# A convolution block on one core: image 0's residual added by TensorE in PSUM, its low parts split by DVE, later residuals loaded in mid-image

## The chip, the cores and the metric

The kernel runs on 1 core of a Trainium2 chip. The metric is the time on the device in microseconds; of several runs the median counts. The engines are TensorE (PE; its weight loads stand apart as PEld), VectorE (DVE), ScalarE (ACT), GpSimd (POOL), and SyncE (SP), which issues almost all DMAs.

## The reference

Input x is 4 images of 128 channels and 96 x 96 pixels, fp32. Two layers, each on a group normalisation of what came before:

```
x = x + L0(gn(x))    # window attention + local convs, axial pooling, depthwise 8x8, batch norm, pointwise 1x1
x = x + L1(gn(x))    # 3x3: first 64 channels with a kernel made of their mean, last 64 static; then a 1x1 fusion
```

The change touches the end of the first layer (the pointwise 1x1 and its residual) and the loads of that residual, x itself.

## The kernel before, in words

All products are made in fp16 with fp32 sums in PSUM: each operand is split in a high part (rounded to fp16) and a low part (the rest), and three products hi*hi, hi*lo, lo*hi are added. There are four stages: preparation of the weights, attention, depthwise convolution, and the **last stage**, from 2168 us on, which is the subject. The stage before it writes the depthwise result to `dw_d` in HBM and loads the residual of image 0, called x(0) here, into `xr[0]` (L1260).

In the last stage each image b goes through:

- **First layer of the image.** 24 groups of 384 pixels, in four quarters (q) of six groups, each quarter in two **halves** (e = 0, 1) of three groups. A half has one buffer `d_in[e]`: SP loads it from `dw_d` (`load_d`, `load_next`, L1483), ACT rounds it to `d_hi[e]` (`split_hi`, L1622), the rest goes to `d_lo[e]`, TensorE multiplies with the pointwise weights into `ps_w[j % 2]` (`pointwise`, L1564, six matmuls: three products for two halves of the output channels), ACT scales the sum and adds the bias into `add[j % 2]` (`pointwise_out`, L1629), DVE adds `add` into the residual `xr[p % 3]` (L1719) and takes its statistics (`taken`, L1715). SP loads the next data of a buffer when its low part is written (`f_dlo`).
- **Normalisation.** After 24 groups DVE makes mean and variance, TensorE averages them over the channel groups (`moments`), DVE and ACT make the coefficients. Then eight pieces of 12 rows are normalised and split (`norm_hi`, `norm_lo`), and SP moves each to `z`, four DMAs a piece (`place`, L1504). ACT may write a piece when the piece two before it has landed (`f_z`).
- **Convolution and fusion.** For each of 24 groups 36 matmuls (`convolve`, L1586), a split of the sum (`branches_hi` on ACT, `branches_lo` on DVE), six matmuls of the fusion (`fuse`, L1597), output with bias to one of three buffers `o_sb` (`fused_out`, L1643), the residual added (`second_layer`, L1733) and stored (`store`, L1510).

Image 0's first layer stands alone at the stage's start, and only there POOL, not DVE, makes the low parts (L1545). The first layers of images 1 to 3 run beside the convolutions of the image before: in groups 6 to 17 (`beside`), two groups of the next image for each. The order on every engine is written out by hand and each engine works in order. On SP: the depthwise loads of image 0, x(1), the first three pieces of z, x(2), and then for each group of each image the depthwise load, the piece, the store; x(3) behind image 1. `xr` has three buffers, so x(3) takes that of x(0). Before group 6 of an image DVE waits for the next image's residual.

The lines that set the order on SP:

```
load_x(1)
for k in range(3):
    place(0, k)
load_x(2)
for b in range(B):
    for n in range(GROUPS):
        if (now := beside(b, n)) and n % 3 < 2:
            load_next(b + 1, now[0], n % 3)
        if now := rows_split(b, n):
            place(*now)
        if b or n:
            store(GROUPS * b + n - 1)
    if b == 1:
        load_x(3)
```

Of the kernel before, what the change touches and what calls it, by code (L numbers as in the profile page):

```python
# [21 lines left out]
F32 = mybir.dt.float32  # L22
# [6 lines left out]
P = 128  # L29
# [48 lines left out]
def build(nc, x, w_qkv, w_local1, bn1_s, bn1_b, w_local2, bn2_s, bn2_b, bands, bnp_s, bnp_b, w_pw,  # L78
          bias_t, bias_n, w_kernel, b_kernel, w_k, b_k, w_static, b_static, w_fuse, b_fuse,
          ident_d, eyes_d, mask_d, negmask_d, pick_d, grp_d, vpool_d, flip_d, out):  # L80
    with ExitStack() as top:
# [1313 lines left out]
        with ExitStack() as ctx:  # L1395
# [11 lines left out]
            ZR = H // PIECES  # L1407
            norm = tile(ctx, "norm", [P, ZR * W], F32)
            zs_hi = [tile(ctx, f"zs_hi{i}", [P, ZR, WP], F16) for i in range(2)]
            zs_lo = [tile(ctx, f"zs_lo{i}", [P, ZR, WP], F16) for i in range(2)]  # L1410
# [12 lines left out]
            f_d = [sem(f"depthwise_loaded{i}") for i in range(2)]  # L1423
            f_zero = sem("finish_borders_zeroed")
            BORDERS = 2 + 4
            f_dhi = sem("depthwise_hi_split")
# [49 lines left out]
            def _(sp):  # L1476
# [42 lines left out]
                for k in range(3):  # L1519
                    place(0, k)  # L1520
                load_x(2)
                for b in range(B):
                    for n in range(GROUPS):
                        if (now := beside(b, n)) and n % 3 < 2:
                            load_next(b + 1, now[0], n % 3)
                        if now := rows_split(b, n):
                            place(*now)
                        if b or n:
                            store(GROUPS * b + n - 1)
                    if b == 1:  # L1530
                        load_x(3)
                store(B * GROUPS - 1)
# [3 lines left out]
            @block.gpsimd  # L1536
            def _(pool):
                for row in (0, HP - 1):
                    pool.memset(z[:, :, row], 0.0).then_inc(f_zero, 1)
                for part in (*zs_hi, *zs_lo):  # L1540
                    pool.memset(ap(part, ZR * WP, 0, P, 0, [[WP, ZR], [WP - 1, 2]]), 0.0).then_inc(f_zero, 1)
                for q in range(TQ):
                    for e in range(2):
                        pool.wait_ge(f_dhi, 2 * q + e + 1)
                        pool.tensor_tensor(d_lo[e][:], d_in[e][:].rearrange("p a b -> p (a b)"), d_hi[e][:],  # L1545
                                           ALU.subtract).then_inc(f_dlo, 1)
                pool.wait_ge(f_zero, BORDERS)

            @block.tensor
            def _(pe):  # L1550
                halves = (slice(0, PIX), slice(PIX, P))

                def pointwise(p, q, j):
# [8 lines left out]
                    for i, (w, d) in enumerate(((wpw_hi, d_hi), (wpw_hi, d_lo), (wpw_lo, d_hi))):  # L1562
                        for half in halves:
                            mm = pe.matmul(ps_w[j % 2][half, 0:GN], w[:, half], d[e][:, s], start=(i == 0), stop=(i == 2))  # L1564
                    mm.then_inc(f_pw, 1)
# [24 lines left out]
                def fuse(m):  # L1590
# [7 lines left out]
                    mm.then_inc(f_cv, 1)  # L1598

                for q in range(TQ):  # L1600
                    for j in range(6):
# [15 lines left out]
            def _(act):  # L1617
# [6 lines left out]
                def pointwise_out(p, q, j):  # L1624
                    n = GROUPS * p + 6 * q + j
                    act.wait_ge(f_pw, n + 1)
                    if past(n - 1):
                        act.wait_ge(f_x1, n - 1)
                    act.activation(add[j % 2][:].rearrange("p (r g k) -> p r g k", r=H // BR, k=PH),  # L1629
# [63 lines left out]
            def _(dve):  # L1693
# [13 lines left out]
                def first_layer(p, q, groups):  # L1707
# [5 lines left out]
                    def taken(j):  # L1713
                        dve.wait_ge(f_x1, GROUPS * p + 6 * q + j + 1)
                        dve.bn_stats(stats[:, q * 6 + j, :], x1(j)).then_inc(f_bn, 1)  # L1715

                    for j in groups:
                        dve.wait_ge(f_add, GROUPS * p + 6 * q + j + 1)
# [59 lines left out]

                dve.wait_ge(f_x[0], 16)
                for q in range(TQ):  # L1780
                    first_layer(0, q, range(6))
                moments(0)
# [103 lines left out]
```

## Time and profile before

| | |
|---|---|
| median of 3 runs | 2631.2 us (2627.17 to 2634.74) |
| the profiled execution | 2633.95 us, its span 2632.2 us |
| mean granted TensorE clock | 0.973 of full speed |
| busy over the span | PE 90%, DVE 79%, ACT 62%, POOL 42% |
| residual loads `xr<-in_x` | 4, of 4608 KB, median 17.7 us from issue to landing |
| moves `z<-zs_hi`, `z<-zs_lo` | 64 each, of 147 KB, median 2.6 and 2.9 us |

All rows come from one profiled execution. Times in the timeline count from the span's start. A timeline row is: start, duration, engine, line, operation, output<-inputs, shape, count, and in brackets the idle time of the engine before it with what ended it. "SPq" is SP issuing a DMA; its duration is that of the issue, and the time to landing stands in the tile views. PEclk is the granted clock as a share of 2.4 GHz; 0.50 is 1.2 GHz.

### The profile page before, as it was taken

The numbers are of one execution on the slowest core, as the hardware profiler recorded it, in microseconds if no ns is written. First come the engines' busy times: TensorE is split into PE (matmuls) and PEld (weight loads), VectorE is DVE, ScalarE is ACT, GpSimd is POOL, SyncE is SP. The second block draws the span as 40 slices with busy tenths as digits, with TensorE's granted clock in tenths as the row PEclk, the third lists the DMA queues.
The fourth block names the chain that finished last, engine by engine and source line by source line (L and its number), as shares of the span: only waits on it lengthen the run. The fifth ranks groups of instructions, "written<-read, shape, count | busy, mean of one in ns | idle before, by whom it ended". The sixth has DMA issues, their size and how long they took to land. (4 is left out here: it accounts for less than half of the span.)

```text
span 2632.2 us, 77634 instructions
## 1 busy us (share of the span) xinstructions
PE 2373.8 (90%) x31302; PEld 1440.1 (55%) x31302; DVE 2070.0 (79%) x3776; ACT 1643.9 (62%) x3047; POOL 1105.6 (42%) x1169
## 2 busy tenths in 40 slices
PE   0279999999999999999999999997799975899899
PEld 0145555555555555555555555554466652566576
DVE  4768888888888888888888888886688857778673
ACT  1147766666667766666666766665688854555453
POOL 1225666666666666666666666665000002000000
PEclk9989999999999999999999999998899996999899
DMA  6224554455445555455444554454999967654742
GB/s 254 80 51 104 120 119 110 108 120 120 105 110 116 119 117 111 109 120 120 106 108 114 120 119 111 110 110 97 243 276 273 270 220 216 180 152 118 214 127 78
DMA packets 268389, 366.86 MB, mean 139 GB/s; under 512 B 175424, under 2 KB 226496, under 8 KB 266496
## 3 DMA queue, kind: packets, MB, share of 16 engines
q1 hardware_dynamic: 263472, 359.42, 53.8%
q8 instruction: 249, 4.08, 0.7%
q10 hardware_dynamic: 4560, 2.48, 0.5%
q14 instruction: 108, 0.88, 0.1%
HBM read 141.20 MB, written 78.64 MB: 84 GB/s over the span
## 5 line engine op out<-in xcount | busy, mean ns | idle before, releaser
L1008 POOL TENSOR_TENSOR p_lo<-p,p_hi 128x512 f16<-128x512 f32 x576 | 682.3, 1185 | 628.2 <-ACT p_hi L926 536.8
L925 ACT ACTIVATE p<-ps 128x512 f32<-128x512 f32 x576 | 343.9, 597 | 136.8 <-PE ps L804 130.9
L1087 DVE TENSOR_REDUCE mx<-ps 128x8 f32<-128x512 f32 x576 | 387.7, 687 | 19.3 <-PE ps L773 10.4
L926 ACT ACTIVATE p_hi<-ps 128x512 f16<-128x512 f32 x576 | 341.0, 592 | 0.0
L1586 PE MATMUL ps_y<-z,wd_hi 128*64 128x384 f16 x864 | 285.9, 331 | 11.1 <-DMA z<-zs_lo 11.1
L710 PE MATMUL ps_l<-slab_hi,wl_hi 128*128 128x384 f16 x864 | 287.9, 333 | 2.3
L712 PE MATMUL ps_l<-slab_hi,wl_lo 128*128 128x384 f16 x864 | 287.1, 332 | 0.0
L711 PE MATMUL ps_l<-slab_lo,wl_hi 128*128 128x384 f16 x864 | 287.0, 332 | 0.0
L1586 PE MATMUL ps_y<-z,ws_hi 128*64 128x384 f16 x864 | 286.0, 331 | 0.0
L1586 PE MATMUL ps_y<-z,wd_lo 128*64 128x384 f16 x864 | 285.7, 331 | 0.0
L1586 PE MATMUL ps_y<-z,ws_lo 128*64 128x384 f16 x864 | 285.5, 331 | 0.0
L820 PEld LDWEIGHTS ps_o<-v_hi,p_hi 128*128 128x128 f16 x2304 | 186.4, 96 | 159.4 <-issue 88.4
L796 PE MATMUL ps<-shift,pick 128*64 128x512 f16 x1152 | 232.9, 401 | 18.4 <-DVE mx L1087 16.4
L820 PE MATMUL ps_o<-v_hi,p_hi 128*128 128x36 f16 x2304 | 239.2, 181 | 3.3 <-POOL p_lo L1008 3.3
L1063 DVE TENSOR_TENSOR v_lo<-ps_p,v_hi 64x192 f16<-64x192 f32 x384 | 143.5, 374 | 122.2 <-ACT v_hi L915 116.5
L821 PE MATMUL ps_o<-v_lo,p_hi 128*128 128x36 f16 x2304 | 232.3, 178 | 0.0
L822 PE MATMUL ps_o<-v_hi,p_lo 128*128 128x36 f16 x2304 | 232.2, 178 | 0.0
L800 PE MATMUL ps<-qblk,kz_hi 128*64 128x256 f16 x2304 | 222.6, 273 | 0.0
L804 PE MATMUL ps<-qblk,kz_lo 128*64 128x256 f16 x2304 | 222.6, 273 | 0.0
L773 PE MATMUL ps<-kblk,q 128*64 128x512 f16 x1152 | 205.1, 381 | 3.3 <-DVE mx L1087 3.3
L915 ACT ACTIVATE v_hi<-ps_p 64x192 f16<-64x192 f32 x384 | 139.5, 363 | 100.7 <-PE ps_p L734 98.5
L1076 DVE TENSOR_SCALAR qblk<-q_st,mask 128x768 f16<-128x768 f16 x384 | 190.3, 536 | 0.0
(208 smaller groups left out, 6412.6 us busy)
## 6 DMA issues: line engine op xcount, KB each, us to landing
qblk<-qblk SPq DMA_DIRECT2D x192, 384.0 KB, 5.2
attn_d<-o_t SPq DMA_DIRECT2D x48, 416.0 KB, 5.9
rest_d<-rest SPq DMA_DIRECT2D x48, 416.0 KB, 6.0
o_in<-attn_d SPq DMA_DIRECT2D x32, 624.0 KB, 8.8
r_in<-rest_d SPq DMA_DIRECT2D x32, 624.0 KB, 10.3
x_rows<-in_x SPq DMA_DIRECT2D x39, 480.0 KB, 6.2
xb<-in_x SPq DMA_DIRECT2D x8, 2304.0 KB, 17.4
kz_hi<-k_hi SPq DMA_DIRECT2D x192, 96.0 KB, 2.9
```

The lines of the kernel that those rows point to most:

```text
L710: pe.matmul(out, w_hi, m_hi, start=start, stop=False)
L711: pe.matmul(out, w_hi, m_lo, start=False, stop=False)
L712: return pe.matmul(out, w_lo, m_hi, start=False, stop=stop)
L796: pe.matmul(ps_2[w % 2][PIX * hh:PIX * hh + PIX, :], pick[:, w, :], shift[s % 2][hh][:], start=True, stop=False)
L820: pe.matmul(out, p_hi[slot][:, two], v_hi[k][:, w, v], start=True, stop=False)
L821: pe.matmul(out, p_hi[slot][:, two], v_lo[k][:, w, v], start=False, stop=False)
L822: mm = pe.matmul(out, p_lo[slot][:, two], v_hi[k][:, w, v], start=False, stop=True)
L925: act.activation(p32[w % SLOTS][:], ps_2[w % 2][:], ACT.Exp)
L926: act.activation(p_hi[w % SLOTS][:], ps_2[w % 2][:], ACT.Exp).then_inc(s_exp, 1)
L1008: pool.tensor_tensor(p_lo[w % SLOTS][:], p32[w % SLOTS][:], p_hi[w % SLOTS][:], ALU.subtract).then_inc(s_plo, 1)
L1087: dve.tensor_reduce(mx[:, w * HALF:(w + 1) * HALF], ps_1[w % 2][:].rearrange("p (h j) -> p h j", h=HALF), AX.X, ALU.max).then_inc(s_max, 1)
L1586: mm = pe.matmul(out_, w[:, j, :], rows_, start=(j == 0 and i == 0), stop=(j == TAPS - 1 and i == 1))
```

## The change

1. In image 0's first layer TensorE adds the residual in PSUM: behind the three products of a group come two fp32 matmuls, 256 times the identity (`scaled`, written once by DVE) times the group's rows of `xr[0]`, since the sums in PSUM are 256 times too large. The rows are read in image order and scattered to the order of the groups' pixels. ACT then writes the finished sum straight into `xr[0]`; `add` and DVE's addition fall away for image 0.
2. In image 0 DVE, not POOL, makes the low parts. Its order is: subtraction for half 0, for half 1, statistics of half 0, subtraction for half 2, statistics of half 1, and so on.
3. x(2) and x(3) are issued behind the store that stands in group 8 of images 0 and 1. x(1) keeps its place.
4. The semaphore `f_x1` counts from image 1 on.

```diff
-                load_x(2)
                 for b in range(B):
                     for n in range(GROUPS):
...
                             store(GROUPS * b + n - 1)
-                    if b == 1:
-                        load_x(3)
+                        if n == 8 and b < 2:
+                            load_x(b + 2)
@@ gpsimd
-                for q in range(TQ):
-                    for e in range(2):
-                        pool.wait_ge(f_dhi, 2 * q + e + 1)
-                        pool.tensor_tensor(d_lo[e][:], d_in[e][:].rearrange("p a b -> p (a b)"), d_hi[e][:],
-                                           ALU.subtract).then_inc(f_dlo, 1)
@@ tensor, pointwise
-                            mm = pe.matmul(ps_w[j % 2][half, 0:GN], w[:, half], d[e][:, s], start=(i == 0), stop=(i == 2))
+                            mm = pe.matmul(ps_w[j % 2][half, 0:GN], w[:, half], d[e][:, s], start=(i == 0),
+                                           stop=(i == 2 and p > 0))
+                    if p == 0:
+                        rows_ = xr[0][:].rearrange("p (r o) -> p r o", r=H // BR)[:, :, (6 * q + j) * W:(6 * q + j + 1) * W]
+                        for half in halves:
+                            mm = pe.matmul(ps_w[j % 2][half, 0:GN].rearrange("p (k r g) -> p r g k", k=PH, r=H // BR),
+                                           scaled[:, half], rows_.rearrange("p r (g k) -> p r g k", k=PH),
+                                           start=False, stop=True)
                     mm.then_inc(f_pw, 1)
@@ scalar, pointwise_out
+                    if p == 0:
+                        rows_ = xr[0][:].rearrange("p (r o) -> p r o", r=H // BR)[:, :, (6 * q + j) * W:(6 * q + j + 1) * W]
+                        act.activation(rows_.rearrange("p r (g k) -> p r g k", k=PH),
+                                       ps_w[j % 2][:, 0:GN].rearrange("p (k r g) -> p r g k", k=PH, r=H // BR),
+                                       ACT.Identity, bias=vec(BPW), scale=UNSCALE).then_inc(f_add, 1)
+                        return
@@ vector, first_layer
+                    if p == 0:
+                        for j in groups:
+                            dve.wait_ge(f_add, 6 * q + j + 1)
+                            taken(j)
+                        return
@@ vector, main
-                dve.wait_ge(f_x[0], 16)
+                dve.tensor_scalar(scaled[:], ident[:], WSCALE, None, ALU.mult).then_inc(f_scaled, 1)
+                split_lo(0, 0, 0)
                 for q in range(TQ):
-                    first_layer(0, q, range(6))
+                    split_lo(0, q, 1)
+                    first_layer(0, q, range(3))
+                    if q + 1 < TQ:
+                        split_lo(0, q + 1, 0)
+                    first_layer(0, q, range(3, 6))
```

How rows move, at three places. SP at the start of image 0's convolutions, before (`xr2` receives x(2); `zs_hi0`, `zs_lo0` and `zs_hi1`, `zs_lo1` are the two buffers of normalised pieces):

```order
-L1504 DMA z<-zs_hi0 64x1176
-L1504 DMA z<-zs_lo0 64x1176
-L1478 DMA xr2<-in_x 128x9216
-L1504 DMA z<-zs_hi1 64x1176
-L1504 DMA z<-zs_lo1 64x1176
```

The load stands there between the third piece of z and the fourth. SP in image 0 with the change, from the store in group 6 to the load in group 12 (`d_in0`, `d_in1` are the buffers of the two halves, `out_0` the output):

```order
+L1485 DMA d_in1<-dw_d 128x12x96
+L1512 DMA out_0<-o_sb0 128x384
+L1512 DMA out_0<-o_sb1 128x384
+L1480 DMA xr2<-in_x 128x9216
+L1485 DMA d_in0<-dw_d 128x12x96
+L1512 DMA out_0<-o_sb2 128x384
+L1485 DMA d_in1<-dw_d 128x12x96
```

The load has moved behind five more pieces of z, eight stores and two depthwise loads; behind it now stand the depthwise loads of the third quarter (groups 9 and 10 issue them) and the stores of groups 8 and later. It is the same in image 1 with `xr0`.

TensorE at the start of the stage with the change, the first two groups (`x2` are the two halves of the output channels):

```order
L1560 MATMUL ps_w0<-d_hi0,wpw_hi 64x384 x2
L1560 MATMUL ps_w0<-d_lo0,wpw_hi 64x384 x2
L1560 MATMUL ps_w0<-d_hi0,wpw_lo 64x384 x2
L1565 MATMUL ps_w0<-xr0,scaled 64x96x4 x2
L1560 MATMUL ps_w1<-d_hi0,wpw_hi 64x384 x2
L1560 MATMUL ps_w1<-d_lo0,wpw_hi 64x384 x2
L1560 MATMUL ps_w1<-d_hi0,wpw_lo 64x384 x2
L1565 MATMUL ps_w1<-xr0,scaled 64x96x4 x2
```

The two rows with `scaled` are new, one in each of the 24 groups; the others are as before.

DVE at the same place with the change (`stats2` are the statistics, three groups to a row):

```order
+L1796 TENSOR_SCALAR scaled<-ident 128x128
+L1715 TENSOR_TENSOR d_lo0<-d_in0,d_hi0 128x1152
+L1715 TENSOR_TENSOR d_lo1<-d_in1,d_hi1 128x1152
+L1727 BN_STATS stats2<-xr0 128x6 x3
+L1715 TENSOR_TENSOR d_lo0<-d_in0,d_hi0 128x1152
+L1727 BN_STATS stats2<-xr0 128x6 x3
+L1715 TENSOR_TENSOR d_lo1<-d_in1,d_hi1 128x1152
```

The subtractions have come to DVE, each one behind the statistics of the half two before it and ahead of those of the half just before it; the rows `xr0<-xr0,add` are gone.

## Rows read from the trace of the kernel before

**Rows 1.** Timeline of TensorE (PE): fusions and one product, images 0 to 2.
```profile
2237.69 0.34 PE L1597 MATMUL ps_c<-f_hi,wf_hi 128*64 128x384 f16 x2
2241.12 0.34 PE L1597 MATMUL ps_c<-f_hi,wf_hi 128*64 128x384 f16 x2
...
2253.75 0.53 PE L1597 MATMUL ps_c<-f_hi,wf_hi 128*64 128x384 f16 x2 [9.01 <-DVE f_lo L1727]
2259.61 0.33 PE L1597 MATMUL ps_c<-f_hi,wf_hi 128*64 128x384 f16 x2
...
2352.74 0.35 PE L1597 MATMUL ps_c<-f_hi,wf_hi 128*64 128x384 f16 x2 [0.72 <-DVE f_lo L1727]
...
2361.88 0.35 PE L1564 MATMUL ps_w<-d_hi,wpw_hi 128*64 128x384 f16 x2 [1.06 <-DVE d_lo L1704]
...
2446.80 0.33 PE L1597 MATMUL ps_c<-f_hi,wf_hi 128*64 128x384 f16 x2
...
2462.97 0.53 PE L1597 MATMUL ps_c<-f_hi,wf_hi 128*64 128x384 f16 x2 [12.57 <-DVE f_lo L1727]
2468.34 0.33 PE L1597 MATMUL ps_c<-f_hi,wf_hi 128*64 128x384 f16 x2
```

**Rows 2.** Timeline of SP: issue of the residual loads x(1) and x(2).
```profile
2207.70 0.75 SPq L1478 DMA_DIRECT2D xr<-in_x  x1
...
2230.69 0.59 SPq L1478 DMA_DIRECT2D xr<-in_x  x1
```

**Rows 3.** Tile views, to landing: x(1); z behind x(2); z ahead; store behind x(0).
```profile
DMA to landing us min/median/max: 15.1/15.1/15.1
...
DMA to landing us min/median/max: 11.2/11.5/13.8
...
DMA to landing us min/median/max: 2.3/2.6/2.7
...
DMA to landing us min/median/max: 18.2/18.2/18.2
```

**Rows 4.** Timeline of the first layer of image 0 and its first convolution.
```profile
2176.48 0.53 PE L1564 MATMUL ps_w<-d_hi,wpw_hi 128*64 128x384 f16 x2 [12.86 <-POOL d_lo L1545]
...
2204.91 2.37 POOL L1545 TENSOR_TENSOR d_lo<-d_in,d_hi 128x1152 f16<-128x1152 f32 x1 [2.22 <-ACT d_hi L1622]
...
2210.59 0.58 ACT L1629 ACTIVATE add<-ps_w,vecs 128x384 f32<-128x384 f32 x1 [0.38 <-PE ps_w L1564]
...
2225.48 0.50 PE L1586 MATMUL ps_y<-z,wd_hi 128*64 128x384 f16 x1 [11.15 <-DMA z<-zs_lo]
```

**Rows 5.** Windows: length, busy (count) PE PEld DVE ACT POOL, PEclk, DMA share, GB/s.
```profile
2153.00:2154.00 1.00, 0.00 (x0) 0.00 (x0) 0.09 (x1) 1.00 (x2) 0.00 (x0) 0.50 0.00 0
...
2175.00:2180.00 5.00, 3.52 (x22) 1.74 (x24) 1.51 (x3) 2.66 (x4) 3.75 (x2) 0.50 0.46 120
```

**Rows 6.** Tile view of d_lo: duration in ns, min/median/max, of DVE's subtraction.
```profile
L1704 DVE TENSOR_TENSOR d_lo<-d_in,d_hi x24: 1339/1343/1359, 2262.0 to 2515.8; 128x1152 f16<-128x1152 f32 x24
```

**Rows 7.** Timeline of the attention stage: fp32 matmuls with 64 columns.
```profile
1003.03 0.57 PE L831 MATMUL ps<-ident,o_n 128*64 128x64 f32 x12
```

**Rows 8.** The line of these fp32 matmuls: duration in ns, min/median/max.
```profile
L831 PE MATMUL ps<-ident,o_n x2304: 222/222/369, 185.4 to 1833.7; 128*64 128x64 f32 x192
```

**Rows 9.** Chain of waits: start, us, what; pointwise products of image 1's third quarter.
```profile
2290.41 1.17 PE ps_w L1564 x12
...
2295.01 0.97 PE ps_w L1564 x12
```

**Rows 10.** DMA issues on the page: count, KB each, median us to landing.
```profile
d_in<-dw_d SPq DMA_DIRECT2D x32, 576.0 KB, 4.4
```

**Rows 11.** Timelines of SP and ScalarE in the middle of image 0.
```profile
2269.36 4.74 SPq L1510 DMA_DIRECT2D out<-o_sb  x2
...
2287.48 1.15 ACT L1622 ACTIVATE d_hi<-d_in 128x1152 f16<-128x1152 f32 x1
```

**Rows 12.** Timeline of PE in the stage before, behind the load x(0).
```profile
2155.32 0.56 PE L1298 MATMUL ps_d<-m_hi,taps_hi 128*96 128x384 f16 x1 [5.32 <-DVE taps_lo L1373]
```

More of the change, by code:

```diff
@@ L1408, in build @@
             norm = tile(ctx, "norm", [P, ZR * W], F32)
+            scaled = tile(ctx, "scaled", [P, P], F32)
             zs_hi = [tile(ctx, f"zs_hi{i}", [P, ZR, WP], F16) for i in range(2)]
@@ L1424, in build @@
             f_zero = sem("finish_borders_zeroed")
+            f_scaled = sem("scaled_identity_written")
             BORDERS = 2 + 4
@@ L1598, in fuse @@
                     mm.then_inc(f_cv, 1)
+                pe.wait_ge(f_x[0], 16)
+                pe.wait_ge(f_scaled, 1)
                 for q in range(TQ):
@@ L1626, in pointwise_out @@
                     act.wait_ge(f_pw, n + 1)
-                    if past(n - 1):
-                        act.wait_ge(f_x1, n - 1)
+                    if p == 0:
[4 more added lines that the diff above has]
+                        return
+                    if n > GROUPS + 1:
+                        act.wait_ge(f_x1, n - 1 - GROUPS)
                     act.activation(add[j % 2][:].rearrange("p (r g k) -> p r g k", r=H // BR, k=PH),
@@ L1713, in taken @@
                     def taken(j):
-                        dve.wait_ge(f_x1, GROUPS * p + 6 * q + j + 1)
+                        if p:
+                            dve.wait_ge(f_x1, GROUPS * (p - 1) + 6 * q + j + 1)
                         dve.bn_stats(stats[:, q * 6 + j, :], x1(j)).then_inc(f_bn, 1)
+                    if p == 0:
[3 more added lines that the diff above has]
+                        return
                     for j in groups:
```

## The prediction

> **What bounds the kernel now.** On the page TensorE is busy for nine tenths of the span, so I looked for the places of the last stage where it is not: first the 5 us windows, then TensorE's timeline with the idle time ahead of each row, then the queue of SyncE (SP) at the same moments, then the landing times by tile. From fusion to fusion an undisturbed step lasts 2241.12 - 2237.69 = 3.43 us. In image 0 two steps, 2241.12 to 2259.61, last 18.49 us, 11.6 more than 6.86; 9.01 of it is idle before 2253.75, the rest mostly half clock after it. In image 2 two steps, 2446.80 to 2468.34, last 21.54 us, 14.7 too many, with 12.57 idle. Image 1 has nothing of that size at the same place: 0.72 and 1.06 us [rows 1]. What images 0 and 2 have in common is a residual load ahead of the stall: x(2) is issued at 2230.69 [rows 2], x(3) at the end of image 1. The z pieces that SP issues behind x(2) need 11.2 to 13.8 us to land, those ahead of it 2.3 to 2.7 [rows 3]. With x(1) it is the same: issued at 2207.70 [rows 2], and the first convolution, which waits for z, starts 17.8 us later at 2225.48 [rows 4]. So a 4.6 MB load holds whatever stands behind it on SP's queue until some 18 us after its issue. Ahead of all this stands image 0's first layer, 2176 to 2211: POOL takes 2.37 us for one subtraction, TensorE starts behind the first of them after 12.86 us without work [rows 4], and its granted clock is 0.50 there [rows 5], the 1.2 GHz level.
>
> **Part 1, the first layer of image 0.** I count it in halves of three groups, eight in all. Removed: 8 POOL subtractions and 24 DVE adds. Added: 8 DVE subtractions of 1.34 us [rows 6] and, per group, two fp32 matmuls (the identity times 256, once for each 64-column half), each of two instructions. No row shows an fp32 matmul of 384 columns. The nearest has 64: twelve instructions within 0.57 us [rows 7], the last alone 0.22 [rows 8], so eleven steps of 32 ns. A group adds four such instructions with six times the columns: 4 x 6 x 32 = 0.77 us. Below, as two fp16 passes that overlap, it would be 0.32 us; above, with nothing of the two halves overlapping, 1.54. I take 0.77, since that row has the same two halves in the same order. A group costs 0.97 / 2 = 0.49 us now at full clock [rows 9], so 1.26 with it, and 2.5 at half clock.
>
> TensorE starts 2.37 - 1.34 = 1.03 us earlier, at 2175.45. Fed without a break I let it reach 2.4 GHz 3.5 us later, about where the window at 0.50 ends [rows 5]; the first three groups are then done at 2181.0. After that a half takes 3 x 1.26 = 3.8 us, if nothing else is longer. ScalarE has a split of 1.15 and three outputs of 0.58 [rows 4], DVE 1.34 and three statistics, estimated at an output's 0.58: both about 3.0. One buffer's ring (load 4.4 [rows 10], split 1.15, subtraction 1.34, some 0.3 of waits) makes 7.2 us for two halves. Both fit, so TensorE is the bound. Six halves end at 2181.0 + 5 x 3.8 = 2200.0. The last subtraction stands behind the statistics of the sixth half, so it ends 0.8 + 1.15 + 1.34 = 3.3 us later, 2203.3, against 2204.91 + 2.37 = 2207.28 now [rows 4]. x(1) is issued right after it, and the convolutions start 17.8 us after x(1): **-4.0 us**. The adds that leave the end of the chain buy nothing more, as z still waits for x(1). With 0.32 us for the fp32 part the buffers' ring bounds (3.6 a half): about -6. With 1.54 (6.1 a half, first half done at 2183): 2183 + 30.5 + 3.3 = 2216.8, that is +9.5.
>
> **Part 2, the loads leave the starts of images 0 and 2.** The chain of splits and z pieces stays there, as in image 1, which waits 0.72 + 1.06 = 1.8 us [rows 1]; say 2. Image 0: 11.6 - 2 = **-9.6**. Image 2: 14.7 - 2 = **-12.7**.
>
> **Part 3, the loads arrive in the middle of images 0 and 1.** SP issues the load after two stores that end at 2269.36 + 4.74 = 2274.10 [rows 11]. Behind it on SP come the depthwise loads for the third quarter and the stores of later groups. The quarter's first load is ready today when ScalarE wants it at 2287.48 [rows 11]; behind the residual it lands near 2274.1 + 17.8 = 2291.9. Then come the split 1.15, the subtraction 1.34 and 0.15 of signals: 2294.5, against 2290.41 now [rows 9]. ScalarE works in order, so the conversion of the branch sums and the fused output queue behind that split, and TensorE stands at its first pointwise matmul: 4.1 us idle. Nothing hides it, because TensorE is full there. The trace holds the very case: x(0), loaded in the stage before, kept a store issued behind it for 18.2 us [rows 3], and TensorE then sat idle for 5.32 us and began again with 0.56 us for 384 columns [rows 12], the granted clock being down at 0.50 by 2153 [rows 5]. So I add what half clock cost after the stall in image 0, 2259.61 - 2253.75 - 3.43 = 2.4 us [rows 1]. Each load: +6.5, both **+13.0**. Below, if the quarter's load lands with the residual itself (15.1 us for x(1) [rows 3]), it is 1.4 us each without loss of clock; if it isn't held at all, nothing. Above, a little later than the 18.2 behind x(0), 8 to 9 each.
>
> **Sum:** -4.0 - 9.6 - 12.7 + 13.0 = -13.3 us. The profiled execution took 2633.95 us (span 2632.2); it lies 2.75 above the median of the runs, 2631.2. A change of 0.3% (7.9 us) is about what can be told from none. From the median: **2618 us**.
>
> **Rivals.**
> *The load in mid-image is hidden.* If the packets of the depthwise loads pass between those of the residual, part 3 is 0 to 2.8: -26.3 to -23.5, 2605 to 2608 us. For it: a quarter's load is small, 576 KB [rows 10]. Against it: the landing times of [rows 3]. The Trainium skill, page "DMA: Bandwidth & Descriptors", section "Issuing engines are not separate DMA queues", says that DMAs of several issuing engines interleave; its section "Queues, rings and completion order" says that on each DMA engine the descriptors of one queue are consumed in ring order. By the first, part 3 would be near nothing, by the second it stands as I have it; all these DMAs are SP's own, and the trace agrees with the second (13.8 us against 2.6). Chance 0.16.
> *The fp32 matmuls do not overlap.* Then part 1 is +9.5 and the sum +0.2: 2631 us, no change. For it: an fp32 form with 384 columns and a scattered PSUM destination is nowhere in the trace. Against: the 32 ns of [rows 7, 8]. Chance 0.13.
> *The clock never rises in the first layer* (the other side). At half clock a group is 2.5 us: 24 end at 2235.5. The first convolution follows some 12 us after (14.9 now, from 2210.59 to 2225.48 [rows 4], with the residual in its way), at 2247.5: part 1 is +22.0, the sum +12.7, 2644 us. Place: TensorE's queue in image 0's first layer. It decides from an average group of about 2.1 us on, where the convolutions start 9 us later than now and all of the gain is gone. For it: the clock stood at 0.50 there [rows 5]. Against: TensorE waited there for POOL and ScalarE, and now has work without a break. Chance 0.07.
> *The change does not do what it says*: if the stalls in images 0 and 2 come from the chain of splits and not from the loads, part 2 is nothing and the sum +9.0, 2640 us. Against: image 1 runs the same chain without them [rows 1]. Chance 0.04.
>
> **Chances.** My forecast has 0.60, within 2612 to 2626 by the bounds of parts 1 and 3. The range 2605 to 2628 adds the hidden load and leaves out the other three. Faster by over 0.3% (under 2623.3): 0.54 of the forecast's 0.60, and 0.16, make 0.70. Within 0.3%: 0.06 of the forecast, the 0.13, and 0.01 of the last two: 0.20. Slower: 0.10.
>
> **What would show it.** Right: no POOL row in the first layer; groups of about 1.26 us at full clock; x(1) issued near 2204; no idle of 9 us or more ahead of a fusion in images 0 and 2; two new idle times of about 4 us on TensorE before a pointwise matmul, at the third quarter of images 0 and 1, each with windows at 0.50 behind it. Wrong: convolutions that start after 2225; no wait of ScalarE for d_in in mid-image; z landing times over 10 us in image 2 with no residual load beside them.

## The result and the profile after

The changed kernel takes **2612.3 us** (2610.84 to 2614.07, 4 runs) against 2630.95 of the kernel before beside it (2627.17 to 2634.74, 4 runs): ratio 0.9929, 95% interval 0.9912 to 0.9947, 18.6 us faster. The forecast was 2618, 13.3 us faster, within 2605 to 2628; 2612.3 lies at the lower end of the 2612 to 2626 that it gave its own mechanism. The profiled execution took 2614.07 us, its span 2612.3 and its mean granted clock 0.982, against 2633.95, 2632.2 and 0.973 before.

The timeline of TensorE after, from the first pointwise product of the first layer:

```profile
2172.80 0.53 PE L1560 MATMUL ps_w<-d_hi,wpw_hi 128*64 128x384 f16 x2 [11.78 <-DVE d_lo L1715]
...
2178.88 0.34 PE L1560 MATMUL ps_w<-d_hi,wpw_hi 128*64 128x384 f16 x2
...
2179.36 0.82 PE L1565 MATMUL ps_w<-xr,scaled 128*64 128x384 f32 x4
2180.01 0.34 PE L1560 MATMUL ps_w<-d_hi,wpw_hi 128*64 128x384 f16 x2
...
2218.08 0.50 PE L1589 MATMUL ps_y<-z,wd_hi 128*64 128x384 f16 x1 [11.70 <-DMA z<-zs_lo]
...
2276.09 0.53 PE L1560 MATMUL ps_w<-d_hi,wpw_hi 128*64 128x384 f16 x2 [4.43 <-DVE d_lo L1715]
...
2379.02 0.35 PE L1560 MATMUL ps_w<-d_hi,wpw_hi 128*64 128x384 f16 x2 [4.45 <-DVE d_lo L1715]
```

The first row answers to that of [rows 4]: TensorE now waits 11.78 us, for VectorE, and no POOL row is left in the first layer. A group of it lasts 2180.01 - 2178.88 = 1.13 us, of which the fp32 part, four instructions in one row, takes 0.65 until the next group starts (its last 0.17 of 0.82 lies beside that group). The first convolution waits 11.70 us for z. In images 0 and 2 no fusion waits for 9 us or more, as two did in [rows 1]; in their place stand two pointwise products that wait for 4.43 and 4.45 us. The queue of SP and ScalarE around it, and the landing times of the residual loads:

```profile
2200.20 0.75 SPq L1480 DMA_DIRECT2D xr<-in_x  x1
...
2255.41 0.43 SPq L1480 DMA_DIRECT2D xr<-in_x  x1
2258.20 0.38 SPq L1485 DMA_DIRECT2D d_in<-dw_d  x1
2259.46 9.10 SPq L1512 DMA_DIRECT2D out<-o_sb  x1
...
2273.48 1.16 ACT L1627 ACTIVATE d_hi<-d_in 128x1152 f16<-128x1152 f32 x1 [4.63 <-DMA d_in<-dw_d]
```

```profile
DMA to landing us min/median/max: 15.0/16.0/16.0
```

x(1) is issued at 2200.20 and the first convolution starts 17.88 us later. x(2) is issued at 2255.41; the depthwise load issued behind it at 2258.20 is what ScalarE waits 4.63 us for, until 2273.48, 18.1 us after x(2)'s issue. The store behind it holds SP for 9.10 us in the issue alone. The clock, in windows with the columns of [rows 5]:

```profile
2175.00:2180.00 5.00, 5.00 (x32) 2.78 (x30) 1.41 (x3) 2.07 (x4) 0.00 (x0) 0.68 0.76 184
2180.00:2185.00 5.00, 5.00 (x46) 2.50 (x44) 3.83 (x6) 3.99 (x7) 0.00 (x0) 1.00 0.35 95
2275.00:2280.00 5.00, 3.91 (x26) 2.22 (x28) 3.65 (x7) 2.70 (x5) 0.00 (x0) 0.50 0.60 154
...
2380.00:2385.00 5.00, 5.00 (x46) 3.02 (x44) 3.31 (x5) 2.11 (x4) 0.00 (x0) 0.70 0.58 157
```

A mean of 0.68 from 2175 to 2180 and 1.00 behind it, with one rise between, puts TensorE at 2.4 GHz from about 2178.2 on (0.32 of 0.50 of 5 us at 1.2 GHz), 5.4 us after its first product; its first three groups take 2178.88 - 2172.80 = 6.08 us. Behind the mid-image wait the window stands at 0.50, and behind the second at 0.70.

Where the 19.9 us between the two profiled executions went is read by stretches of the last stage. The start of that stage moves from one execution to the next for reasons ahead of it, where the kernels are alike: its first split is at 2172.82 us before and 2170.10 after, and anywhere from 2169.36 to 2176.00 in the profiles below. So the table counts from the first split to the first fusion, then from image to image (first fusion to first fusion; image 3 with the rest to the end of the span), in us. The last columns are the median of the timed runs and its ratio to the kernel before, measured beside it.

| kernel | to 1st fusion | image 0 | image 1 | image 2 | image 3 | stage | median | ratio, 95% |
|---|---|---|---|---|---|---|---|---|
| before | 61.44 | 107.29 | 98.37 | 110.36 | 81.92 | 459.38 | 2630.95 | |
| after | 56.08 | 103.28 | 102.38 | 98.99 | 81.47 | 442.20 | 2612.32 | 0.9929 (0.9912-0.9947) |
| loads_only | 61.37 | 103.30 | 103.54 | 97.82 | 81.96 | 447.99 | 2620.42 | 0.9955 (0.9941-0.9969) |
| layer_only | 56.02 | 107.15 | 96.81 | 111.39 | 82.12 | 453.49 | 2627.50 | 0.9985 (0.9976-0.9994) |
| slices | 55.66 | 96.24 | 98.51 | 97.79 | 81.97 | 430.17 | 2605.71 | 0.9901 (0.9888-0.9915) |
| act_queue | 55.85 | 99.87 | 101.56 | 99.16 | 81.70 | 438.14 | 2611.14 | 0.9926 (0.9912-0.9939) |
| split_alone | 56.05 | 100.21 | 102.58 | 97.40 | 82.06 | 438.30 | 2614.50 | 0.9935 (0.9922-0.9949) |
| psum_alone | 58.93 | 102.79 | 102.01 | 99.08 | 82.03 | 444.84 | 2617.93 | 0.9944 (0.9929-0.9959) |
| fp32_twice | 68.09 | 101.41 | 102.43 | 97.21 | 82.09 | 451.23 | 2626.10 | 0.9979 (0.9970-0.9988) |
| x1_slices | 52.49 | 109.26 | 98.86 | 100.74 | 81.97 | 443.32 | 2616.39 | 0.9942 (0.9929-0.9954) |
| after_again | 56.20 | 102.28 | 102.93 | 99.22 | 81.63 | 442.26 | 2615.43 | 0.9935 (0.9922-0.9949) |
| x1_early | 52.07 | 102.41 | 99.78 | 99.08 | 82.13 | 435.47 | 2607.96 | 0.9907 (0.9894-0.9921) |
| x1_first | 54.92 | 96.47 | 99.58 | 97.99 | 81.80 | 430.76 | 2605.55 | 0.9899 (0.9885-0.9912) |
| x1_early_dve | 54.64 | 100.55 | 101.27 | 98.77 | 81.24 | 436.47 | 2609.53 | 0.9914 (0.9900-0.9927) |

Of the 19.9 us, 17.2 are the stage's: -5.4 ahead of the first fusion, -4.0 in image 0, +4.0 in image 1, -11.4 in image 2, -0.4 after it. The other 2.7 lie ahead of the stage, in work that the change doesn't touch.

### The profile page after: what moved, and what is told of

Read it like the earlier page. It is cut to its first block and busy times, and to the rows that moved or that the text cites. A ratio compares the mean times of both kernels' runs of the same rounds, so it can differ in the third digit from the quotient of the medians.

```text
span 2612.3 us, 77779 instructions
## 1 busy us (share of the span) xinstructions
PE 2374.6 (91%) x31398; PEld 1443.9 (55%) x31398; DVE 2059.3 (79%) x3761; ACT 1645.4 (63%) x3047; POOL 1087.6 (42%) x1161
## 5 line engine op out<-in xcount | busy, mean ns | idle before, releaser
L796 PE MATMUL ps<-shift,pick 128*64 128x512 f16 x1152 | 232.1, 400 | 18.5 <-DVE mx L1087 16.3
```

The source lines that it names most:

```text
L796: pe.matmul(ps_2[w % 2][PIX * hh:PIX * hh + PIX, :], pick[:, w, :], shift[s % 2][hh][:], start=True, stop=False)
```

## Experiments

**Which part is worth what.** loads_only is the kernel before with the loads moved and nothing else; layer_only is the changed kernel with the loads put back.

```
loads_only, to before.py           layer_only, to after.py
-                load_x(2)         +                load_x(2)
+  if n == 8 and b < 2:            -  if n == 8 and b < 2:
+      load_x(b + 2)               -      load_x(b + 2)
-  if b == 1:                      +  if b == 1:
-      load_x(3)                   +      load_x(3)
```

> The kernel before with only the residual loads of images 2 and 3 moved to the middle of images 0 and 1; the first layer stays as before, with GpSimd's subtraction and VectorE's addition. Theory (three separate terms: 4.7 us from the first layer, some 24 us from the starts of the images, 12.7 us given back in mid-image): -11.4 us against the kernel before, 2617 to 2622 us; the idle of 9 us and more ahead of a fusion is gone and two idle times of 4.4 us on TensorE stand in front of a pointwise matmul of images 1 and 2. Rival A (the gain is the first layer's, with GpSimd out of it): within 2 us of the kernel before, 2629 to 2633. Rival B (the stalls at the images' starts came from the chain of splits, not from the loads): the 9 us stalls stay, and the time is above the kernel before by the 12.7 us of mid-image, 2640 to 2645.

> The changed kernel with the residual loads of images 2 and 3 put back to the starts of images 0 and 2: only the first layer of image 0 differs from the kernel before. Theory: -4.7 us against the kernel before, 2624 to 2628 us; x(1) issued some 34.6 us after the stage's first depthwise load (as in the changed kernel), the stalls of 9 us and more at the starts of images 0 and 2 back, no idle of 4 us in mid-image. Rival A (the gain is all the first layer's): 2611 to 2614. Rival B (what the first layer wins is lost again in image 0's first wait, since the residual loads run on the same queue): 2629 to 2633.

loads_only: 2620.4 us, the stage 11.4 shorter, as the theory had it. Its timelines show the first layer as it was, GpSimd's subtraction among it, and TensorE's two new waits:

```profile
2189.77 2.37 POOL L1544 TENSOR_TENSOR d_lo<-d_in,d_hi 128x1152 f16<-128x1152 f32 x1 [2.22 <-ACT d_hi L1621]
...
2190.20 2.35 DVE L1718 TENSOR_TENSOR xr<-xr,add 128x384 f32<-128x384 f32 x1 [0.37 <-ACT add L1628]
...
2192.95 0.53 DVE L1718 TENSOR_TENSOR xr<-xr,add 128x384 f32<-128x384 f32 x1
...
2282.08 0.53 PE L1563 MATMUL ps_w<-d_hi,wpw_hi 128*64 128x384 f16 x2 [3.54 <-DVE d_lo L1703]
...
2386.79 0.43 PE L1563 MATMUL ps_w<-d_hi,wpw_hi 128*64 128x384 f16 x2 [3.80 <-DVE d_lo L1703]
```

The two waits are 3.54 and 3.80 us, 0.6 to 0.9 short of the 4.4 expected. The chain of splits without the loads gives no stall of 9 us, so rival B is out, and a first layer left as it was takes nothing of the 11.4, so rival A is. The same rows hold something that the prediction had not used: one addition of VectorE takes 2.35 us beside GpSimd's 2.37, and 0.53 without it.

layer_only: 2627.5 us, within the 2624 to 2628 of its theory, the stage 5.9 shorter, and both stalls are back on TensorE's timeline:

```profile
2247.40 0.53 PE L1601 MATMUL ps_c<-f_hi,wf_hi 128*64 128x384 f16 x2 [9.49 <-DVE f_lo L1745]
...
2455.58 0.53 PE L1601 MATMUL ps_c<-f_hi,wf_hi 128*64 128x384 f16 x2 [13.71 <-DVE f_lo L1745]
```

In the stage the two parts add up: -11.4 and -5.9 make -17.3, against -17.2 with both. By the medians they are -10.8 and -3.7, together -14.5 against -18.6; the intervals of the ratios are too wide to tell these apart.

**What in the load costs: its bytes, its place in the queue, or the queue.** slices cuts each of the two loads into 24, one behind the store of each group; act_queue leaves the load whole and issues it from ScalarE.

```
slices
+  def load_slice(b, n):
+      s = slice(n * GN, (n + 1) * GN)
+      sp.dma_start(xr[b % 3][:, s], x[b]...[:, s]).then_inc(f_x[b % 3], 16)
-  if n == 8 and b < 2:
-      load_x(b + 2)
+  if b < 2:
+      load_slice(b + 2, n)
act_queue (in ScalarE's loop, behind split_hi; the lines on SP removed)
+  if n == 9 and b < 2:
+      if b: act.wait_ge(f_o, GROUPS * b)      # x(0)'s buffer is free
+      load_x(b + 2)
```

> The changed kernel with each residual load of images 2 and 3 cut into 24 slices of 384 columns (196 KB), one issued behind the store of each group of the image before the previous one: the same bytes, and no DMA has more than one slice ahead of it. Theory (it is the place behind 4.6 MB in SP's queue that costs): both mid-image idles of 4.4 us go and the half-clock windows behind them too, -12 us against the changed kernel, 2598 to 2603 us; SP's issue of a store no longer takes 9 us. Rival (it is the bytes that cost, in whatever order, because the 16 DMA engines are short in the middle of an image): the idle is spread into many short waits for d_lo, the time stays at 2608 to 2614 us.

> The changed kernel with the residual loads of images 2 and 3 issued by ScalarE, in group 9 of images 0 and 1, in one piece as before, so that they run on ScalarE's queue and not on SP's. Theory (order within one queue): the depthwise load issued 2.8 us behind it shares the engines and lands in 5 to 9 us in place of 15.3; it is needed some 13 us after its issue, so both idles of 4.4 us go: 2598 to 2604 us. Rival (a DMA engine works its requests off in the order in which they come, from whatever queue): the depthwise load still lands 15 us or more after its issue, the two idles stay, 2610 to 2614 us. A third way: the queues share, the residual takes longer than 18 us, and a store or an image's rows wait instead: 2604 to 2610 us.

slices: 2605.7 us, the stage 430.17, which is 12.0 shorter than the changed kernel's, as expected in the profiled execution. By the ratios it is 7 to 9 us faster than the changed kernel (0.9901 against 0.9929, and 0.9935 when that was run again), and the median lies 2.7 above the range that was given. Ahead of image 0's products one wait of 0.36 us is left, and the window that stood at 0.50 stands at 1.00:

```profile
2245.49 0.35 PE L1564 MATMUL ps_w<-d_hi,wpw_hi 128*64 128x384 f16 x2 [0.36 <-DVE d_lo L1719]
```

```profile
2275.00:2280.00 5.00, 5.00 (x66) 3.53 (x62) 4.88 (x9) 2.28 (x5) 0.00 (x0) 1.00 0.79 218
```

The same bytes cost next to nothing when nothing has to wait behind 4.6 MB of them: the rival falls.

act_queue: 2611.1 us, no different from the changed kernel (its stage is 4.1 us shorter in the profiled execution, as is that of split_alone below, which has the loads on SP's queue). The timelines of ScalarE, SP and TensorE, then the landing times of the residual and of SP's depthwise loads there:

```profile
2253.83 0.34 ACTq L1622 DMA_DIRECT2D xr<-in_x  x1
...
2257.13 0.38 SPq L1485 DMA_DIRECT2D d_in<-dw_d  x1
2258.38 8.12 SPq L1512 DMA_DIRECT2D out<-o_sb  x1
...
2269.57 0.58 ACT L1655 ACTIVATE o_sb<-ps_c,vecs 128x384 f32<-128x384 f32 x1 [3.35 <-DMA out<-o_sb]
...
2273.93 0.35 PE L1558 MATMUL ps_w<-d_hi,wpw_hi 128*64 128x384 f16 x2 [3.34 <-DVE d_lo L1720]
```

```profile
DMA to landing us min/median/max: 15.3/15.4/15.4
...
DMA to landing us min/median/max: 4.2/7.1/14.1
```

The depthwise load (issued 2257.13, on SP's queue) still took 14.1 us, against 15.3 in the changed kernel, the store behind it still held SP for 8.12 us in its issue, and TensorE still waited 3.34. ScalarE now stood first at its wait for a store, 3.35 us; the depthwise load landed as that work was done (0.17 us of wait for it, at 2271.26), so either of the two would have held it. The theory's landing of 5 to 9 us fell, and the time is in the rival's range. But the rival's reason, that an engine works off requests in the order in which they come, isn't what the packets show. Here is the DMA view of the changed kernel from 2258 to 2267 us and of act_queue from 2256 to 2267, both while the residual loads (q1 is SP's queue, q10 ScalarE's):

```profile
DMA packets 103, 3.78 MB, mean 420 GB/s; under 512 B 0, under 2 KB 0, under 8 KB 0
...
DMA packets 229, 4.28 MB, mean 389 GB/s; under 512 B 3, under 2 KB 117, under 8 KB 117
...
q10 hardware_dynamic: 113, 4.09, 87.2%
q1 hardware_dynamic: 115, 0.18, 4.2%
```

In the changed kernel only the residual's packets move. In act_queue the two queues move nearly the same number of packets, 113 and 115, but 4.09 MB against 0.18, and take 87.2% of the DMA engines' time against 4.2%. A packet of the residual is 36 KB, one partition's row; SP's are 1.5 KB, those of the store that stands ahead of the depthwise load. The depthwise load's own packets are of 384 B (`d_in` has rows of 96 fp32): only 3 under 512 B move in these 11 us, and 3166 in the 6 us behind them. So the load stood behind a store on its own queue, and that queue got one small packet for each large one. The Trainium skill, page "DMA: Bandwidth & Descriptors", section "Queues, rings and completion order", has each DMA engine take turns between the queues that have work, a packet at a time. The trace agrees (113 to 115). Had the queues shared by bytes, the load, 4.4 us alone [rows 10], would have needed about twice that, an estimate of 9 us. A residual on ScalarE's queue with small packets was not tried.

**Which half of the first layer's edit counts.** Both of these have the loads in mid-image, as loads_only (neither half) and the changed kernel (both).

```
split_alone, to loads_only: the low parts by VectorE, the residual added by VectorE
-  for q in range(TQ): for e in range(2): pool.tensor_tensor(d_lo[e]...)
+  split_lo(0, 0, 0)
+  for q in range(TQ):
+      split_lo(0, q, 1); first_layer(0, q, range(3))
+      if q + 1 < TQ: split_lo(0, q + 1, 0)
+      first_layer(0, q, range(3, 6))
psum_alone, to after.py: the reverse of it, the residual in PSUM
```

> The kernel with only the loads moved (first layer as before), and in the first layer only the subtraction of the low parts taken from GpSimd to VectorE; the residual is still added by VectorE. To be read as the time from the first split to the first fusion: 61.4 us with neither part of the first layer's edit, 56.1 with both. Before, one addition of each half took 2.35 us in place of 0.54 while GpSimd subtracted. Theory: VectorE then has 1.36 + 3 x 0.93 = 4.2 us a half against 4.58, and TensorE starts 1.0 us earlier: 57.0 to 58.5 us, so 3 to 4 of the 5.3 us. Rival A (the two parts add up, each worth about half): 58.5 to 59.5. Rival B (nothing without the residual's move, since VectorE becomes the bound): 60.5 to 62.

> The changed kernel with only the subtraction of the first layer's low parts given back to GpSimd; the residual still enters by the fp32 matmuls. Theory: TensorE starts 1.0 us later, and a half is bounded by the chain of ScalarE's split 1.16, GpSimd's 2.37 and the group that waits for it, about what TensorE needs (3.53 us): 57.0 to 58.5 us from the first split to the first fusion, so it too keeps 3 to 4 of the 5.3 us. Rival A (parts add up): 58.5 to 59.5. Rival B (GpSimd's subtraction was the whole cost): 60.5 to 62.

split_alone needs 56.05 us to its first fusion: all of the gain, more than theory and rivals had. psum_alone needs 58.93, over its theory and within rival A's range; but parts of 5.3 and 2.4 us don't add up to 5.3, so rival A is out. Rows of split_alone (VectorE, SP, TensorE), then GpSimd in psum_alone:

```profile
2196.50 1.34 DVE L1698 TENSOR_TENSOR d_lo<-d_in,d_hi 128x1152 f16<-128x1152 f32 x1
2197.76 1.02 DVE L1713 TENSOR_TENSOR xr<-xr,add 128x384 f32<-128x384 f32 x2
...
2200.56 1.34 DVE L1698 TENSOR_TENSOR d_lo<-d_in,d_hi 128x1152 f16<-128x1152 f32 x1
...
2206.38 0.75 SPq L1478 DMA_DIRECT2D xr<-in_x  x1
...
2224.07 0.50 PE L1580 MATMUL ps_y<-z,wd_hi 128*64 128x384 f16 x1 [10.81 <-DMA z<-zs_lo]
```

```profile
2187.09 2.37 POOL L1546 TENSOR_TENSOR d_lo<-d_in,d_hi 128x1152 f16<-128x1152 f32 x1 [1.16 <-ACT d_hi L1632]
2191.42 2.37 POOL L1546 TENSOR_TENSOR d_lo<-d_in,d_hi 128x1152 f16<-128x1152 f32 x1 [1.96 <-ACT d_hi L1632]
2195.03 2.37 POOL L1546 TENSOR_TENSOR d_lo<-d_in,d_hi 128x1152 f16<-128x1152 f32 x1 [1.24 <-ACT d_hi L1632]
```

With the split on VectorE a half lasts 2200.56 - 2196.50 = 4.06 us, VectorE full, two additions in 1.02 where one took 2.35. That the residual in PSUM makes halves of 3.53 buys next to nothing here: x(1) is issued 30.38 us after the first split, and 30.10 with it, since its first three groups, mostly at half clock, pay more for the fp32 matmuls (6.08 us against 2.90 without them) than those of full clock. The stage of split_alone is even 3.9 us shorter than the changed kernel's, as its two mid-image waits were 3.24 and 3.29 us in that execution; by the ratios (0.9935 against 0.9929) the two kernels are alike. From x(1) on both wait the same: 2224.07 - 2206.38 = 17.69 us. In all ten profiles where x(1) is loaded whole, the first convolution starts 17.7 to 18.7 us after its issue. In psum_alone GpSimd's starts stand 4.33 and 3.61 us apart by turns, as it waits for ScalarE's split 1.16 to 1.96 us: the chain is the bound, and one half in two is longer than I took it for.

The Trainium skill, page "SBUF — State Buffer", section "Who interferes with whom", says that an instruction of VectorE with two inputs in SBUF contends with one of GpSimd that reads SBUF. The rows of loads_only agree (2.35 us against 0.53).

**Is TensorE the bound of the first layer.** fp32_twice issues each pair of fp32 matmuls twice, on half the weights.

```
+  for last in (False, True):
       for half in halves:
           mm = pe.matmul(..., scaled[:, half], ..., start=False, stop=last)
-  dve.tensor_scalar(scaled[:], ident[:], WSCALE, None, ALU.mult)
+  dve.tensor_scalar(scaled[:], ident[:], WSCALE / 2, None, ALU.mult)
```

> The changed kernel with each pair of fp32 matmuls issued twice on half the weights. One pair took 0.65 us of a group at full clock and 1.28 at half by the trace. Theory (TensorE bounds the changed first layer): 24 more pairs, some 4 of them at half clock, 17 to 18.5 us more from the first split to the first fusion, 73 to 74.5 us in all, and the whole kernel 17 to 18.5 us slower than the changed one, 2628 to 2632 us. Rival (ScalarE's and VectorE's chain bounds it and the pairs lie beside it): 0 to 8 us more. By the prediction's price of 0.77 us it would be 20 us.

```profile
2190.91 0.34 PE L1560 MATMUL ps_w<-d_hi,wpw_hi 128*64 128x384 f16 x2
...
2192.69 0.34 PE L1560 MATMUL ps_w<-d_hi,wpw_hi 128*64 128x384 f16 x2
...
2212.36 0.75 SPq L1480 DMA_DIRECT2D xr<-in_x  x1
...
2231.08 0.50 PE L1590 MATMUL ps_y<-z,wd_hi 128*64 128x384 f16 x1 [8.80 <-DMA z<-zs_lo]
```

These are rows of TensorE, SP and TensorE again. A group lasts 1.78 us against 1.13: one more pair costs 0.65. A half grows by 1.80, from 3.53 to 5.33, where three pairs make 1.95: TensorE is the bound of the changed layer but for some 0.15 us a half. But the first fusion comes only 12.0 us later, not 17 to 18.5. The layer itself is 13.6 us longer up to its last group, as its first three groups, mostly at half clock, took only 1.48 us more (7.56 against 6.08). x(1) is issued 40.59 us after the first split, 10.5 later than in the changed kernel, because it follows the last split, and what TensorE still has to do then, four groups, lies beside x(1)'s transfer: z is waited for 8.80 us in place of 11.70. By the ratios the whole kernel is 12 to 13 us slower than the changed one, by the profiled stage 9.0, as images 0 and 2 came out 1.9 and 1.8 us shorter in that execution.

**Taking x(1) out of the way, and a faster version.** With the other loads in slices, x(1) was sliced too, in three ways; x1_early_dve is x1_early without the fp32 matmuls.

```
x1_slices      1 slice behind each half's load, 4 behind place(0, 2), 2 a group for n < 6
x1_early       2 slices behind each half's load, 4 behind place(0, 2), 1 a group for n < 4
x1_first       3 slices behind each half's load
all:  load_x(1) removed; slices of x(2), 4 in 3 groups, from n = 6 of image 0
x1_slices: those of x(3) likewise in image 1; the others: 1 a group through image 1
```

> The changed kernel again, on the chip of the runs that it is to be set beside. Every theory: 2609 to 2615 us; the stage from its first split to its end 442 us, first fusion 56.1 us after the first split.

> All residual loads of the last stage in slices of 384 columns: those of image 1, one behind each half's loads of the first layer, four behind the first rows placed, two a group in the first six groups of image 0; those of images 2 and 3, four in three groups from group 6 on. Theory: nothing of 4.6 MB stands ahead of the first rows of z any longer; they were issued by 43 us after the first split and landed at 48.0, and should land 2.7 us behind their issue: first convolution 2.8 us earlier than with the residuals of images 2 and 3 alone in slices (55.7 to 52.9 us from the first split to the first fusion), the stage 427 us, and the kernel 2599 to 2604 us. Rival A (z's landing is late for its own sake, with or without the load): no gain, stage 430, 2604 to 2607. Rival B (the slices delay the first layer's own loads, or two slices and four copies of z a group are more than the DMA engines carry): first layer or image 0 longer by 3 us or more, 2606 to 2612.

> All residual loads in slices of 384 columns as in the run with image 1's residual in slices, but those of image 1 earlier: two behind each half's load in the first layer (16), four behind the first rows placed, one a group in the first four groups of image 0; the residual of image 2 from group 6 of image 0 on, that of image 3 one a group through image 1. Theory (the last run lost 10.6 us because the last slices were issued 5 us after VectorE had come to its wait for them, not because the engines could not carry them): that idle goes, first fusion 52.5 us after the first split, image 0 96 to 98 us, the stage 426 to 429 us, the kernel 2599 to 2604 us. Rival A (too many bytes at the start of image 0): an idle of over 3 us stays in image 0, 2606 or more. Rival B (slices in the first layer delay its own loads): first fusion over 55 us, 2604 to 2610.

> As the run with image 1's slices early, but all 24 of them in the first layer, three behind each half's load: 1,152 KB a half of 3.5 us, 334 GB/s, where windows of the middle of an image showed up to 453. Theory (the DMA engines carry it): first fusion 52 to 53.5 us after the first split, stage 426 to 429 us. Rival (the first layer's loads come late behind three slices and two splits in a row wait for them): first fusion 54 to 60 us, 2604 to 2612 us.

> The run with image 1's slices early, with the residual of the first layer added by VectorE as in the kernel before, so without the fp32 matmuls; the low parts are subtracted by VectorE. With the load of image 1 ahead of the first rows, the fp32 matmuls were worth nothing (first fusion 56.05 us after the first split without them, 56.08 with), though the statistics came 0.8 us earlier with them. Theory (the load of image 1 hid the end of the first layer): with it out of the way the 0.8 us show, first fusion 53.0 to 53.8 us against 52.5. Rival (the fp32 matmuls gain nothing at all): 52.2 to 52.7.

The changed kernel again: 2615.4 us, just above what was written; stage 442.26 and first fusion at 56.20, as they were.

x1_slices got its gain of 3.2 us ahead of the first fusion, so z's landing was not late for its own sake, and lost 13.0 in image 0 against slices, where TensorE waited 10.64 us in one place. At 2616.4 us it is above every range that was written. The timelines of TensorE, SP and VectorE:

```profile
2216.03 0.50 PE L1599 MATMUL ps_y<-z,wd_hi 128*64 128x384 f16 x1 [8.70 <-DMA z<-zs_lo]
...
2247.18 0.91 SPq L1484 DMA_DIRECT2D xr<-in_x  x2
...
2251.31 1.36 DVE L1725 TENSOR_TENSOR d_lo<-d_in,d_hi 128x1152 f16<-128x1152 f32 x1 [9.50 <-DMA xr<-in_x]
```

The first convolution waits 8.70 us for z, not 11.70. The last slices are issued at 2247.18, 5.4 us after VectorE, idle for 9.50 us up to 2251.31, had come to its wait for them. x1_early put them earlier and got the first fusion at 52.07; SP and VectorE there:

```profile
2241.18 0.60 SPq L1484 DMA_DIRECT2D xr<-in_x  x1
...
2245.08 1.36 DVE L1727 TENSOR_TENSOR d_lo<-d_in,d_hi 128x1152 f16<-128x1152 f32 x1 [2.32 <-DMA xr<-in_x]
```

VectorE's wait shrank to 2.32 us and TensorE's to 3.46, and did not go, which speaks for rival A in its number, and 2608.0 us is above the theory's 2599 to 2604. The reason is still the issue: SP issued the slice of the fourth group at 2241.18, a microsecond and a half before VectorE wanted it, because SP works in order and stands at z's pieces before. x1_first has no such slices and no such wait (image 0 96.47), but its first fusion comes 2.8 us later than x1_early's, as the rival had it: behind three slices ScalarE waits for the depthwise load in two halves, with the DMA engines full (share 1.08 in a window, whose columns are those above):

```profile
2192.81 1.17 ACT L1635 ACTIVATE d_hi<-d_in 128x1152 f16<-128x1152 f32 x1 [0.61 <-DMA d_in<-dw_d]
...
2197.14 1.17 ACT L1635 ACTIVATE d_hi<-d_in 128x1152 f16<-128x1152 f32 x1 [0.69 <-DMA d_in<-dw_d]
```

```profile
2195.00:2200.00 5.00, 4.26 (x40) 2.03 (x36) 3.52 (x6) 2.69 (x4) 0.00 (x0) 1.00 1.08 309
```

The theory wanted 334 GB/s and went by a window with 453. That window, 2260 to 2265 of the changed kernel, has the engines as full (1.06) but with packets of 36 KB; with packets under 2 KB, as here, full engines moved 288 to 309 GB/s.

It comes to 2605.6 us, faster than the changed kernel beside it (0.9899, 0.9885 to 0.9912, against 0.9935, 0.9922 to 0.9949) and like slices (0.9901), which leaves x(1) whole: what it gains at z it pays in the first layer. Both beat the kernel before. Against the changed kernel x1_first is clear beside it; the interval of slices (0.9888 to 0.9915) just touches the first of the changed kernel (0.9912 to 0.9947) and is clear of the second.

x1_early_dve: first fusion at 54.64 against 52.07. With x(1) out of the way the fp32 matmuls are worth 2.6 us there, more than the 0.5 to 1.3 of the theory; 1.75 of it is there at the first convolution. That the load had hidden it fits, as with x(1) whole the two came out alike (56.08 and 56.05). By the medians (0.9914 against 0.9907) it can't be told.

## Why the prediction came out as it did

- **What bounds it**: held. A 4.6 MB load delays what is issued after it by some 18 us, in the first layer, at the images' starts and in mid-image. I said "on SP's queue"; act_queue shows that ScalarE's queue is no way out for it, since the queues take turns by packets, of 36 KB there and 1.5 KB or less on SP's.
- **Part 1, -4.0**: measured -4.7 to the first convolution (47.98 us after the first split against 52.66) and -5.4 to the first fusion. The last 0.7 was no term of mine: the first convolutions ran at half clock for 4.45 us in place of 5.73. The chain was right: the last subtraction, x(1), 17.8 us (17.88 measured). Sizes were off: a group 1.13 us, not 1.26, as the fp32 part took 0.65 and not 0.77; the clock rose 5.4 us after the start, not 3.5, so the first three groups took 6.08, not 5.55; a half 3.53, not 3.8. In part they cancel: +0.5 us in the first three groups and -1.35 in the five halves behind them. The reading missed why a half took 4.58 us before: GpSimd's subtraction held VectorE's addition. The subtraction's move alone gives the whole gain, so the residual's move into PSUM, which most of part 1's working is about, was worth nothing measurable with x(1) whole.
- **Part 2, -9.6 and -12.7**: held, with loads_only as the proof. By the table image 0 gained 4.0 net; with its mid-image step 6.6 too long (11.25 us against 4.62) that is -10.6. Image 2 gained 11.4, since 2.7 us of short waits are left, more than the 2 allowed.
- **Part 3, +13.0**: right in its chain. Idle 4.43 and 4.45 (4.1 forecast), the split of the depthwise load 18.1 us after x's issue (17.8 forecast for its landing), half clock behind it, the two steps +6.6 and +6.1. slices gives 12.0 back in the stage. That the two steps fit so closely is partly luck: with the same two loads they were +3.2 to +6.4 in other profiles (7.85 us in split_alone, where 4.62 is undisturbed), by how long TensorE waited and stayed at half clock. Image 1 as a whole came out only 4.0 longer, because its short waits at the start fell from 2.1 us (1.8 of it in [rows 1]) to 0.4. Other kernels with the same loads show 0.7 to 1.8 there; what sets them was not tried.
- **The sum**, -13.3: the stage gave -17.2. The missing 3.9 are 1.4 up to the first fusion, 0.9 and 2.5 in images 0 and 1 and 0.4 in image 3, less 1.3 too much in image 2. By the medians it is -18.6, and -17.9 in after_again. The ends of the forecast's own 2612 to 2626 do not come out of the bounds that parts 1 and 3 name.
- **Rivals**: the load is not hidden (4.4 us of idle); the fp32 halves overlap; the clock rises; the stalls come from the loads. Each was decided by a row above. The hidden load had the most to be said for it: the small packets would have to pass between the large ones, and on one queue none does (no packet under 8 KB in 9 us). The turning point of 2.1 us a group, given with the clock's rival, follows from the chain through x(1); by the path that prices that rival's 2.5 it is 2.0. The group came to 1.28 on average.

## What to carry to other kernels

A large load costs by what is issued after it until it has landed: cut it into pieces of a store's size and issue them between the small transfers, early enough that none stands behind a wait of the issuing engine. Issuing it from another engine did not free the small transfers, as its packets were far larger than theirs: count packets, not bytes. Before an operation is moved to an idle engine, look at what its neighbours last while it runs: an addition of 0.53 us that takes 2.35 is part of its price. And when a stretch ends at a transfer, only what starts that transfer earlier counts; the rest shows once the transfer is out of the way.

## Not expected of the hardware

- The residual on ScalarE's queue delayed SP's depthwise load nearly as much as on SP's own: 14.1 us to landing against 15.3, against 4.4 undisturbed. The two queues moved 113 and 115 packets in that time, of 36 KB and of 1.5 KB.
- Full DMA engines moved 453 GB/s in packets of 36 KB and 288 to 309 in packets under 2 KB.
- Behind a 4.6 MB load SP stands in the issue of a store, 9.10 us (8.12 with the load on ScalarE's queue), so that it can't even issue what would come next; in the same stretch with slices the longest issue was 3.3.
- A pair of fp32 matmuls of 384 columns and 64 rows of output each took 0.65 us in all at full clock: the four instructions, 0.49 us each, overlap.
- The same work ahead of the last stage ends up to 6.6 us apart from one execution to the next.
